# A DLRM tower with pairwise attention: two thirds of the main product's columns as split single passes, and the weights transposed by VectorE into the block-diagonal operand

## The edit

Of the six chunks of a set, four instead of three go through the split: `high` and `low` grow from 1056 to 1408 columns, and `main_a`'s third chunk becomes three fp32r passes, which wait for `low_made`. The first two sets stay whole. `normed_t` and all copies into `diag` are gone: VectorE transposes each quarter of the partitions of `normed` with an instruction of its own, which writes `diag` with a strided output; two quarters come after the remainders of the iteration at t = 4 of the next tile, and two at t = 6. The ring of `emb` goes from 14 to 13 blocks, and `ids_raw` shares memory with `weighted`.

```diff
     CHUNK = HALF // 3
+    PLAIN = 2 * CHUNK
+    SPLIT = 2 * HALF - PLAIN
     X_RING, SPLIT_RING, FM_RING = 3, 3, 3
-    FIELD_RING, EMB_RING, EMB_SEMS = 12, 14, 4
+    FIELD_RING, EMB_RING, EMB_SEMS = 12, 13, 4
     GATHER_AHEAD = 3
...
-        ids_raw = sb("ids_raw", [P, TILES + SETS], int32)
         base = sb("base", [P, 2], int32)
...
         x = sb("x", [P, X_RING, 2 * HALF])
-        high = sb("high", [P, SPLIT_RING, HALF], fp32r)
-        low = sb("low", [P, SPLIT_RING, HALF], fp32r)
+        high = sb("high", [P, SPLIT_RING, SPLIT], fp32r)
+        low = sb("low", [P, SPLIT_RING, SPLIT], fp32r)
         fm = sb("fm", [P, FM_RING, 2 * HALF])
...
         normed = sb("normed", [P, FIELDS, KEPT])
-        normed_t = sb("normed_t", [P, FIELDS, TSETS])
         diag = sb("diag", [P, TSETS, GROUPS, FIELDS])
...
         attn_out = sb("attn_out", [P, BATCH])
+        ids_raw = weighted[:, :, :].rearrange("p b f -> p (b f)")[:, 0:TILES + SETS].bitcast(int32)
         ident = sb("ident", [P, P])
...
         normed_ready = sem("normed_ready")
-        weights_turned = sem("weights_turned")
         diag_ready = sem("diag_ready")
-        last_diag_ready = sem("last_diag_ready")
...
         def _(sp):
-            sp.dma_start(ids_raw[:, :], ids_cols).then_inc(index_loaded, 16)
+            sp.dma_start(ids_raw, ids_cols).then_inc(index_loaded, 16)
             sp.dma_start(attn_w[:, :], attn_w_t).then_inc(consts_loaded, 16)
...
                     "p (v g) -> p v g", g=GROUPS)).then_inc(gnn_ready, 1)
-
-            def fill_diag(T, groups=range(GROUPS)):
-                pool.wait_ge(weights_turned, T + 1)
-                wait(pool, final_filled, TBLOCKS * T)
-
-                n = min(TBLOCKS * (T + 1) + 2, BLOCKS)
-                pool.wait_ge(gnn_ready, n)
-                for k in range(EMB_SEMS):
-                    block_landed(pool, min(n - 1 + GATHER_AHEAD, BLOCKS - 1) - k)
-                for t in range(min(T + 2, TILES - 1), min(T + 2, TILES - 1) - 2, -1):
-                    pool.wait_ge(last_gathered[t % 2], 16 * (t // 2 + 1))
-                for g in groups:
-                    q = slice(TSETS * g, TSETS * (g + 1))
-                    wait(pool, diag_ready, GROUPS * T + g - groups[0])
-                    nc.gpsimd.tensor_copy(diag[q, :, g, :], normed_t[q, :, :].rearrange("p i t -> p t i")).then_inc(
-                        diag_ready, 1)
...
                 T = n // TBLOCKS
-                if n % TBLOCKS == 2 and T >= 1:
-                    fill_diag(T - 1)
-                    pool.wait_ge(diag_ready, GROUPS * T)
                 set_columns(n)
...
                     gather_block(n + GATHER_AHEAD)
-            fill_diag(TILES - 1, range(2, GROUPS))
...
                     dve.wait_ge(main_done, 2 * (s - SPLIT_RING) + 2)
-                nc.vector.tensor_tensor(low[:, s % SPLIT_RING, :], x[:, s % X_RING, HALF:2 * HALF],
+                nc.vector.tensor_tensor(low[:, s % SPLIT_RING, :], x[:, s % X_RING, PLAIN:2 * HALF],
                                         high[:, s % SPLIT_RING, :].bitcast(fp32), ALU.subtract).then_inc(low_made, 1)
...
                 dve.wait_ge(scale_step, 2 * T + 2)
-                wait(dve, weights_turned, T)
+                wait(dve, diag_ready, GROUPS * T)
                 scale = total[:, 2:3]
...
-            def softmax_turn(T):
+            def softmax_turn(T, groups):
+
                 dve.wait_ge(normed_ready, NORM_OPS * (T + 1))
-                wait(dve, diag_ready, GROUPS * T)
-                nc.vector.transpose(normed_t[:, :, :].rearrange("p i t -> p (i t)"),
-                                    normed[:, :, :].rearrange("p i j -> p (i j)")).then_inc(weights_turned, 1)
+                wait(dve, final_filled, TBLOCKS * T)
+                for g in groups:
+                    q = slice(TSETS * g, TSETS * (g + 1))
+                    nc.vector.transpose(diag[q, :, g, :].rearrange("p t i -> p i t"), normed[q, :, :]).then_inc(
+                        diag_ready, 1)
...
                     softmax_norm(T - 1)
-                if t == 2 and T >= 1:
-                    softmax_turn(T - 1)
+                if t in (BSETS, BSETS + 2) and T >= 1:
+                    softmax_turn(T - 1, range(t - BSETS, t - BSETS + 2))
                 if e == 2 * BSETS:
...
             softmax_norm(T)
-            softmax_turn(T)
-            dve.wait_ge(weights_turned, TILES)
-            dve.wait_ge(final_filled, TBLOCKS * T)
-            for g in range(2):
-                q = slice(TSETS * g, TSETS * (g + 1))
-                nc.vector.tensor_copy(diag[q, :, g, :], normed_t[q, :, :].rearrange("p i t -> p t i")).then_inc(
-                    last_diag_ready, 1)
+            softmax_turn(T, range(GROUPS))
             for n in range(TBLOCKS * T, BLOCKS):
...
                     act.wait_ge(main_done, 2 * (s - SPLIT_RING) + 2)
-                nc.scalar.activation(high[:, s % SPLIT_RING, :], x[:, s % X_RING, HALF:2 * HALF], ACT.Copy).then_inc(
+                nc.scalar.activation(high[:, s % SPLIT_RING, :], x[:, s % X_RING, PLAIN:2 * HALF], ACT.Copy).then_inc(
                     high_made, 1)
...
+            def passes(s, c, to):
+                cols = slice(CHUNK * c - PLAIN, CHUNK * (c + 1) - PLAIN)
+                h, l = high[:, s % SPLIT_RING, cols], low[:, s % SPLIT_RING, cols]
+                nc.tensor.matmul(to, attn_w_high[:, :], h, start=True, stop=False)
+                nc.tensor.matmul(to, attn_w_low[:, :], h, start=False, stop=False)
+                return nc.tensor.matmul(to, attn_w_high[:, :], l, start=False, stop=True)
+
             def main_a(s):
...
                 at = slot("A", s)
-                for c in range(3):
+                whole = 3 if s < WHOLE else 2
+                for c in range(whole):
                     last = nc.tensor.matmul(main_psum[:, at + c, 0:CHUNK], attn_w[:, :],
                                             x[:, s % X_RING, CHUNK * c:CHUNK * (c + 1)], start=True, stop=True)
+                if s >= WHOLE:
+                    pe.wait_ge(low_made, split(s))
+                    last = passes(s, 2, main_psum[:, at + 2, 0:CHUNK])
                 last.then_inc(main_done, 1)
...
                     return
-                pe.wait_ge(low_made, split(s))
                 for c in range(3):
-                    cols = slice(CHUNK * c, CHUNK * (c + 1))
-                    h, l = high[:, s % SPLIT_RING, cols], low[:, s % SPLIT_RING, cols]
-                    to = main_psum[:, at + c, 0:CHUNK]
-                    nc.tensor.matmul(to, attn_w_high[:, :], h, start=True, stop=False)
-                    nc.tensor.matmul(to, attn_w_low[:, :], h, start=False, stop=False)
-                    last = nc.tensor.matmul(to, attn_w_high[:, :], l, start=False, stop=True)
+                    last = passes(s, 3 + c, main_psum[:, at + c, 0:CHUNK])
                 last.then_inc(main_done, 1)
...
                 if n % TBLOCKS == 0:
-                    pe.wait_ge(diag_ready, GROUPS * (T + 1) - (2 if T == TILES - 1 else 0))
-                    if T == TILES - 1:
-                        pe.wait_ge(last_diag_ready, 2)
+                    pe.wait_ge(diag_ready, GROUPS * (T + 1))
                 for v in range(BSETS):
```

## What the kernel has to compute

```python
e = stack([tbl_f[ids[:, f]] for f in range(33)], axis=1)     # 1024 x 33 x 128
row, col = triu_indices(33, k=1)                             # 528 pairs of fields
inner = e[:, row] * e[:, col]                                # 1024 x 528 x 128
fm = relu(einsum('bpd,ad->bpa', inner, attn_W) + attn_b)
scores = einsum('ba,bpa->bp', gnn_feature, fm)
attn = softmax(scores, axis=1)
attn_output = einsum('bp,bpd->bd', attn, inner) * 100.0
h = concatenate([gnn_feature, attn_output, gnn_feature], axis=1)
y = relu(relu(h @ W_top1 + b_top1) @ W_top2 + b_top2) @ W_top3
```

## Baseline

| | |
|---|---|
| Time, median of 3 runs | 1289.76 us (1288.33 to 1290.39) |
| Profiled execution's own time | 1288.18 us |
| Span of the profile | 1286.4 us |
| TensorE matmul (PE) busy | 1252.0 us, 97% |
| TensorE weight load (PEld) busy | 887.1 us, 69% |
| VectorE (DVE) busy | 1063.3 us, 83% |
| ScalarE (ACT) busy | 901.9 us, 70% |
| GpSimd (POOL) busy | 657.9 us, 51% |
| Granted TensorE clock | 0.997 of full speed |

### Its profile

One profiled execution on the slowest core, in us unless ns is written; L12 is line 12 of the kernel. 1 busy time (PEld: TensorE's weight loads), 2 busy tenths in 40 slices (PEclk: granted clock), 3 DMA queues, 4 the chain that ended last, 5 costly groups with the idle time before them and its releaser, 6 DMA issues.

```text
span 1286.4 us, 22060 instructions
## 1 busy us (share of the span) xinstructions
PE 1252.0 (97%) x8902; PEld 887.1 (69%) x8902; DVE 1063.3 (83%) x726; ACT 901.9 (70%) x1004; POOL 657.9 (51%) x430
## 2 busy tenths in 40 slices
PE   7999999999999999999999999999999999999999
PEld 6666666777667776777667677677766677667766
DVE  5877789888988889888898889988898888988854
ACT  3777776777767777777767777677776777677752
POOL 7855449445565446745475543944546544662001
PEclk9999999999999999999999999999999999999999
DMA  3000000000000000000000000000000000000000
GB/s 95 26 17 17 13 14 18 15 13 17 9 20 18 13 14 11 22 14 17 17 9 20 16 13 15 16 14 17 17 9 18 15 13 16 9 18 9 1 1 1
DMA packets 10637, 20.77 MB, mean 16 GB/s; under 512 B 5029, under 2 KB 5802, under 8 KB 10538
## 3 DMA queue, kind: packets, MB, share of 16 engines
q0 software_dynamic: 8448, 17.32, 5.2%
q1 hardware_dynamic: 1946, 2.05, 0.5%
q10 hardware_dynamic: 144, 0.00, 0.0%
HBM read 19.34 MB, written 0.00 MB: 15 GB/s over the span
## 4 chain that ended last, share of the span: by engine, by line
PE 85%; DVE 7%; issue 5%; ACT 3%; DVEq 0%; POOL 0%; POOLq 0%
PE main_psum L588 32%; PE scores_psum L627 16%; PE main_psum L612 11%; PE main_psum L614 9%; PE main_psum L613 9%; PE main_psum L641 4%; DVE x L353 4%; DVE low L360 3%; PE main_psum L712 2%; PE main_psum L655 2%; ACT fm L484 2%; PE main_psum L663 1%; ACT weights L521 1%; DVE neg_max L385 0%; PE scores_psum L641 0%
## 5 line engine op out<-in xcount | busy, mean ns | idle before, releaser
L484 ACT ACTIVATE fm<-main_psum,attn_bias 128x1056 f32<-128x1056 f32 x512 | 583.3, 1142 | 315.0 <-PE main_psum L614 208.9
L353 DVE TENSOR_TENSOR x<-fields 128x2112 f32<-128x2112 f32 (+1 forms) x257 | 617.1, 2406 | 157.0 <-PE main_psum L588 151.4
L237 POOL DMA_INDIRECT emb<-table,index x256 | 492.4, 1923 | 69.5 <-issue 61.2
L588 PE MATMUL main_psum<-x,attn_w 128*128 128x352 f32 x1536 | 507.3, 466 | 9.4 <-ACT fm L484 7.7
L588 PEld LDWEIGHTS main_psum<-x,attn_w 128*128 128x128 f32 x1536 | 278.3, 189 | 129.0 <-ACT fm L484 10.2
L360 DVE TENSOR_TENSOR low<-x,high 128x1056 fp32r<-128x1056 f32 x254 | 333.9, 1354 | 4.5 <-ACT high L492 4.2
L612 PE MATMUL main_psum<-high,attn_w_high 128*128 128x352 f32 x762 | 290.1, 381 | 18.3 <-DVE low L360 17.4
L492 ACT ACTIVATE high<-x 128x1056 fp32r<-128x1056 f32 x254 | 273.5, 1077 | 19.9 <-DVE x L353 19.9
L627 PE MATMUL scores_psum<-fm,gnn_col 128*32 128x264 f32 x4096 | 254.4, 389 | 0.0
L614 PE MATMUL main_psum<-low,attn_w_high 128*128 128x352 f32 x762 | 248.3, 326 | 0.0
L613 PE MATMUL main_psum<-high,attn_w_low 128*128 128x352 f32 x762 | 247.7, 325 | 0.0
(11 more groups left out here) (60 smaller groups left out, 330.9 us busy)
## 6 DMA issues: line engine op xcount, KB each, us to landing
emb<-table,index POOLq DMA_INDIRECT x256, 3.6
w<-w_top SPq DMA_DIRECT2D x1, 768.0 KB, 4.6
gnn<-gnn_t SPq DMA_DIRECT2D x1, 512.0 KB, 3.6
w<-w_top SPq DMA_DIRECT2D x1, 512.0 KB, 5.7
ids_raw<-ids_cols SPq DMA_DIRECT2D x1, 132.0 KB, 2.3
last_emb<-table,index POOLq DMA_INDIRECT x8, 4.4
attn_w<-attn_w_t SPq DMA_DIRECT2D x1, 64.0 KB, 2.0
out<-result SPq DMA_DIRECT2D x4, 0.9 KB
```

The source lines that it names most:

```text
L237: nc.gpsimd.indirect_dma_start(out=emb[:, n % EMB_RING, v, :], out_offset=None, in_=table, in_offset=bass.IndirectOffsetOnAxis(ap=index[:, ...
L353: nc.vector.tensor_tensor(to.rearrange("p (g k i) -> p g k i", g=rows, k=SHIFTS), left, right, ALU.mult).then_inc(product_ready, 1)
L484: nc.scalar.activation(fm[:, s % FM_RING, HALF * part:HALF * (part + 1)].rearrange("p (c n) -> p c n", c=3), main_psum[:, at:at + 3, 0:CHU ...
L588: last = nc.tensor.matmul(main_psum[:, at + c, 0:CHUNK], attn_w[:, :], x[:, s % X_RING, CHUNK * c:CHUNK * (c + 1)], start=True, stop=True)
```

## A guess before measuring

TensorE was taken as the bound in the steady part. The sum was 1289.8 - 26 + 13 + 3 + 1 = 1281 us, set at 1279 because some waits may fall into one another, range 1262 to 1296.

## On the chip

The kernel now needs 0.84% more time.

The changed kernel takes 1297.56 us (median of 8 runs) where the kernel before takes 1288.18 us beside it: a ratio of 1.0084, 95% interval 1.0057 to 1.011. It is slower by 9.4 us; 1279 us was forecast, 11 us less than the 1289.8 that the forecast started from.

The account below looks back on a forecast made before the run.

Parts of the forecast that it names:

- Its first step: TensorE's steady part: a `main_a` chunk as three single passes takes 0.49 us instead of 0.59, saving 26 us over 254 sets.
- The one way to end slower that it named: TensorE: each further change between single and plain passes costs 0.2 us, 51 us back against 26, time about 1332 us.
- from one of 1.27 us to four, 3.8 us more: VectorE at each of seven tile ends: four transposes replace one of 1.27 us, adding 3.8 us.
- 5.7 us a tile: VectorE at a tile end: without GpSimd's copies, two remainders and two products lose their slowdown, 5.7 us together.
- VectorE's work at a tile end falls by 2 us: VectorE at a tile end: work falls by 2 us, but comes in two lumps of 2.5 us onto a smaller reserve.
- some 4 a tile: TensorE's waits for remainders: from 17.4 us before to 30 after, some 4 us a tile.
- where 13 were put: The sum's term for TensorE's added waits for remainders, from 17.4 us to 30: plus 13 us.
- The 3 us put for ScalarE's longer copies beside the exponentials: ScalarE: its longer copies beside the exponentials add an estimated 3 us.
- The 1 us for the transposes before the last tile's final products: End of the last tile: transposes before its final products add about 1 us.
- the reserve of VectorE before: VectorE's spare time in two sets with side work: 1.3 us before the change, some 0.6 us after.

## Review

### Why the prediction was wrong

Its first step was right: a chunk of 352 columns in three single passes costs 0.10 us less than a plain one, 26 us in 254 sets. The steady time from one pair of scores to the next, an interval of two sets, fell from 8.69 to 8.44 us and with side work from 10.08 to 9.86, 29 us in 127 intervals. The one way to end slower that it named, 0.2 us for each further change between plain and single passes, did not appear. It gave 0.14 to a slower result, and the slower result came from elsewhere.

The step that failed was the size of VectorE's transposes: "from one of 1.27 us to four, 3.8 us more". It carried the duration of a transpose with contiguous output to one that writes elements 132 apart, 528 bytes. These took 2.09 us each, so 8.4 us a tile instead of 5.1. **This stride is the main cause of the slower result.** With the same transposes writing contiguously (into the wrong places of `diag`, the same amount of work), each took 1.27 us and the kernel 1268.7 us, 28.9 less than the 1297.6 of the changed kernel, 1.5% faster than before and 10 us below the forecast. With each transpose cut to a single block of 32 x 32, which leaves most of `diag` unfilled, it took 1246.7 us.

The Trainium skill, in "SBUF — State Buffer", section "Door 1: The DMA port swizzle", says that consecutive accesses want to fall into one 16-byte line and that each crossing to a new one pays. The measured 2.09 against 1.27 us goes that way for a VectorE store; that page gives no price for one.

The forecast set against the transposes that GpSimd's copies into `diag` go, and with them the slow stretch of VectorE beside them, 5.7 us a tile. That was read rightly. Without the copies two remainders (`low`) took 3.15 us at a tile's end; in the kernel with the longer split and the copies still there they took 6.82. The Trainium skill, "SBUF — State Buffer", section "SBUF: two separate sides", says that GpSimd and VectorE lock a shared port pair against each other when VectorE's instruction has two SBUF inputs and GpSimd's reads SBUF; the remainder has two, the copy reads SBUF, and the trace agrees in direction with its 6.82 against 3.15 us.

"VectorE's work at a tile end falls by 2 us" so became a rise by 1.4 us (8.4 - 1.3 - 5.7). TensorE's waits were put at 30 us for remainders, "some 4 a tile", and nothing for `diag`. A second thing was missing there: the place. In the kernel before, GpSimd's copies began in tile 2 as soon as the weights were transposed, at 186.1 us, and ended at 200.5, 8 us before the final products at 208.2, beside VectorE's work. In the kernel after, VectorE came to the transposes only behind its products (`x`) and remainders, at 195.4 and 207.5 us, and the final products started 0.04 us after the last, at 211.7. I had counted the transposes as a load on VectorE, and not `diag` as a deadline for TensorE. With the split left at half and only the transposes moved, TensorE waited 22.6 us for `diag` and just 7.0 for remainders, and the kernel took 1309.1 us, 21 more than before. In the changed kernel the waits for remainders and `diag` are 38.6 us for 17.4 before, 21 us more where 13 were put. With contiguous output they were 22.7 us (12.6 and 10.1), below the 30 forecast: the deadline was overlooked, but it took the long transposes to make it dear.

A third item was not in the sum. Behind TensorE's waits at a tile's end (2.8 us for a remainder, then 1.6 to 3.0 for `diag`) the granted clock fell. In six of the seven tiles it fell between the two waits, where the wait for `diag` hid it. In three it fell behind the second, over work on the chain (0.61 over 4.4 us in one), and the third interval of these tiles is 17.8 us where the others have 16.2: 3 x 1.65 = 5 us. The kernel before lost 1.4 us in this way in each of two tiles, so that by an estimate from these intervals some 2 us of the 9.4 are the clock's. With contiguous transposes the waits were 1.0 and 1.4 us, the mean clock was 0.999, and all seven intervals were 12.75 or 12.78 us.

The 3 us put for ScalarE's longer copies beside the exponentials did not come: TensorE waited 7.6 us for ScalarE's results after and 7.7 before, and VectorE made its remainders there without idling. The 1 us for the transposes before the last tile's final products was about right (0.7 behind the last scores). One reading was off and entered no term: the reserve of VectorE before, given as 1.3 us, is 1.6 by the forecast's own durations (10.1 less 8.5).

The parts do not add. The longer split without the moved transposes measured a ratio of 1.0005 (0.9995 to 1.0014), the moved transposes without the longer split 21 us slower, both 9 us slower. Beside GpSimd's copies the longer remainders are stretched, and the split did not pay; in that kernel the shorter ring of `emb` also made the copies start 10 us later in six of the seven tiles, and how much of its loss is the ring's stays open. Moving the transposes frees the remainders, and so the split gets back part of what the transposes lose.

The start stays open: 1.8 us of the loss lies before the first scores, where the warm-up took 11.8 us instead of 10.8 and the clock at 20 to 25 us was 0.66 instead of 1.00. The four kernels of the experiments show 0.66 to 0.75 there too, one without the longer split and one without the moved transposes, so neither of these is needed for it. The kernel before has only one trace.

### What to carry to other kernels

Take an instruction's duration with its output's stride: a fused store that saves a copy can cost more than half again on the engine that is nearly full, here 2.09 us for 1.27. When work moves from an idle engine to the one that feeds the bound one, ask when its result is needed and what stands in that engine's queue ahead of it, not only how much there is in sum. A smaller ring bought to make room can move such a result too, as it did with the copies that follow the gathers. And a gain in steady work is worth only what the stretches leave in which another engine sets the pace: 29 us here went into seven intervals.

### What the hardware showed that was not expected

- A VectorE transpose of 32 x 1056 float32 takes 1.27 us with a contiguous output and 2.09 us with one whose elements lie 528 bytes apart; the one of 128 x 1056, contiguous, takes 1.27 us as well.
- TensorE's granted clock fell behind two waits of 2.8 and 3.0 us close together (0.61 over the next 4.4 us), and did not around waits of 1.04 and 1.44 us (1.00 over 12.8 us). Equal waits did not always have the same effect: in the kernel before it fell behind a wait of 1.9 us in two of seven tiles, and in the kernel after it fell in six tiles between the waits, where it costs nothing, and in three over work on the chain, where it cost 1.65 us.
- Two remainders of 128 x 1408 took 3.15 us alone and 6.82 us beside GpSimd's copies of 32 x 1056.
